# A second tile of each turn fetched by column copies on ScalarE in a graph layer

## The diff under test

A second tile of each dense chunk, the one before the last, no longer comes from the bursts. The table is also kept transposed in SBUF (64 features of two nodes in one column, two nodes a column), built during the mixed rounds from seven slabs. For each edge of the tile ScalarE copies one column, whose number is a register, with a scale of 0 or 1 for each partition that keeps the half of its node; TensorE then turns and folds the 128 columns by one product into the PSUM tile that holds the edge part. The burst that this frees picks a second tile of a main chunk (SPARE2), which GpSimd does not gather. The row transfers of the last tile are split 117 to 11 instead of 80 to 48. Their indices are shifted to byte addresses in advance and laid out so that each of nine batches (before: eight) starts at a line of 64 bytes; row numbers and column numbers of ScalarE share a line. The blocks of q are all fetched at the end instead of four of five earlier, since their place now holds the transposed table.

```diff
...
-SPARE = 1
-BATCHES = 8
-SP_ROWS = 80
+SPARE, SPARE2 = 1, 9
+SP_ROWS = 117
 ACT_ROWS = P - SP_ROWS
-SP_PARTS, ACT_PARTS = 4, 2
+SP_PARTS = 4
+BATCHES = 9
+LINE = 16
+LIST = BATCHES * LINE
+
+
+def portions(n):
+    ends = [n * i // BATCHES for i in range(BATCHES + 1)]
+    return [(ends[i], ends[i + 1]) for i in range(BATCHES)]
+
+
+SP_AT, COLS_AT = portions(SP_ROWS), portions(P)
+ACT_AT = []
+for first, end in COLS_AT:
+    taken = ACT_AT[-1][1] if ACT_AT else 0
+    ACT_AT.append((taken, min(ACT_ROWS, taken + LINE - (end - first))))
+assert ACT_AT[-1][1] == ACT_ROWS
...
+        table_T = sb("table_T", [P, COLS])
+        raw = table_T[:, COLS - RAW * T * H:COLS]
...
         FAR = bass.ds((T - 1) * H, H)
-
-        def row_values(engine, rows_list, i, n):
+        GAP = bass.ds((T - 2) * H, H)
+
+        def registers(engine, values, top):
             _, found = nc.values_load_multi_w_load_instructions(
-                rows_list[0:1, i * n:(i + 1) * n], engines=bass.OrderedEngineSet([engine]), min_val=0, max_val=N - 1,
+                values, engines=bass.OrderedEngineSet([engine]), min_val=0, max_val=top,
                 skip_runtime_bounds_check_because="src names a node")
             return found
+
+        def row_at(row):
+            return table_bytes[bass.ds(row, 4 * H)]
+
+        def slot_row(e):
+            return rows[e:e + 1, SLOTS, FAR].bitcast(U8)
...
             def load_list(b):
-                sp.dma_start(sp_list[:], far_row[bass.ds(b, 1), 0:SP_ROWS]).then_inc(sp_list_landed, 16)
+                sp.dma_start(sp_list[:], lists_dram[bass.ds(b, 1), 0:LIST]).then_inc(sp_list_landed, 16)
+
+            def load_parity(b, first=False):
+                if not first:
+                    sp.wait_ge(cols_ready, BATCHES * b)
+                for half in range(2):
+                    sp.dma_start(parity[half * H:half * H + H, :],
+                                 parity_dram[bass.ds(b, 1), half * P:half * P + P].broadcast_to([H, P])).then_inc(
+                                     parity_landed, 16)
 
             def fetch_rows(b, i, first=False):
-                n = SP_ROWS // BATCHES
+                lo, hi = SP_AT[i]
                 if i == 0:
                     sp.wait_ge(sp_list_landed, 16 * b + 16)
                     if not first:
                         sp.wait_ge(msg_ready, super_chunk(b - 1, TURN) + 1)
                     sp.nop(nofuse=True)
-                for j, row in enumerate(row_values(mybir.EngineType.SP, sp_list, i, n)):
-                    e = i * n + j
-                    sp.dma_start(rows[e:e + 1, SLOTS, FAR], table[bass.ds(row, 1), :]).then_inc(
-                        sp_far_landed[i * SP_PARTS // BATCHES], 16)
+                for j, row in enumerate(registers(mybir.EngineType.SP, sp_list[0:1, i * LINE:i * LINE + hi - lo], LAST_ROW)):
+                    sp.dma_start(slot_row(lo + j), row_at(row)).then_inc(sp_far_landed[i * SP_PARTS // BATCHES], 16)
...
+            def load_slab(u):
+                if not isinstance(u, int) or u > 0:
+                    sp.wait_ge(slab_turned, u)
+                sp.dma_start(sq[:, 0:PER * H].rearrange("p (r h) -> p r h", h=H),
+                             by_low[:, bass.ds(u * PER, PER), :]).then_inc(slab_landed, 16)
...
+                    if d == 0:
+                        fetch_rows(s, BATCHES - 1)
+                    if d == 1 and not last:
+                        load_parity(s + 1)
                     if not last and p > TURN:
                         fetch_rows(s + 1, p - TURN - 1)
...
+            for i in range(FB):
+                load_q(i)
...
+            gather(MAIN0 - 1, ring(MAIN0 - 1), T - 1, part2_landed)
+
+            def super_round(s, last=False):
                 for d in range(STEPS):
                     k = ring(MAIN0 + d)
                     if d == SPARE:
-                        gather(super_main(i, d), k, T - 1, part_landed)
+                        gather(super_main(s, d), k, T - 1, part_landed)
+                    elif d == SPARE2 and not last:
+                        gather(super_main(s, d), k, T - 1, part2_landed)
                     else:
-                        gather(super_main(i, d), k, T, rows_landed[k])
+                        gather(super_main(s, d), k, T, rows_landed[k])
...
             def fetch_rows(b, i, first=False):
-                n = ACT_ROWS // BATCHES
+                (lo, hi), (col, end) = ACT_AT[i], COLS_AT[i]
                 if i == 0:
                     act.wait_ge(act_list_landed, 16 * b + 16)
+                    act.wait_ge(parity_landed, 32 * b + 32)
                     if not first:
                         act.wait_ge(msg_ready, super_chunk(b - 1, TURN) + 1)
+                        act.wait_ge(u_ready, super_chunk(b - 1, TURN) + 1)
                     act.nop(nofuse=True)
-                for j, row in enumerate(row_values(mybir.EngineType.Activation, act_list, i, n)):
-                    e = SP_ROWS + i * n + j
-                    nc.scalar.dma_start(rows[e:e + 1, SLOTS, FAR], table[bass.ds(row, 1), :]).then_inc(
-                        act_far_landed[i * ACT_PARTS // BATCHES], 16)
+                found = registers(mybir.EngineType.Activation, act_list[0:1, i * LINE:i * LINE + hi - lo + end - col], LAST_ROW)
+                for j, row in enumerate(found[0:hi - lo]):
+                    nc.scalar.dma_start(slot_row(SP_ROWS + lo + j), row_at(row)).then_inc(act_far_landed, 16)
+                for j, node in enumerate(found[hi - lo:]):
+                    e = col + j
+                    node = nc.s_assert_within(node, 0, COLS - 1, skip_runtime_bounds_check_because="src names a node")
+                    one = nc.scalar.activation(cols[:, e:e + 1], table_T[:, bass.ds(node, 1)], ACT.Copy,
+                                               scale=parity[:, e:e + 1])
+                one.then_inc(cols_ready, 1)
...
+            def copy_slab(u, i):
+                act.wait_ge(slab_turned, u + 1)
+                act.wait_ge(raw_h_ready, i)
+                nc.scalar.copy(table_T[:, bass.ds(u * (PER // 2) * P, PER // 2 * P)],
+                               ps_table_T[:, 0:PER // 2 * P]).then_inc(slab_copied, 1)
...
+            def dense_edge_part(b, at, far=True):
                 pe.wait_ge(edge_landed[SLOTS], 16 * b + (16 * RAW + 16))
-                nc.tensor.matmul(ps_edge[at][:, 0:T * H], edge[:, SLOTS, :], w_edge[:], start=True,
-                                 stop=True).then_inc(u_ready, 1)
+                if not far:
+                    nc.tensor.matmul(ps_edge[at][:, 0:T * H], edge[:, SLOTS, :], w_edge[:], start=True,
+                                     stop=True).then_inc(u_ready, 1)
+                    return
+                nc.tensor.matmul(ps_edge[at][:, 0:T * H], edge[:, SLOTS, :], w_edge[:], start=True, stop=False,
+                                 skip_group_check=True)
+                pe.wait_ge(cols_ready, BATCHES * b + BATCHES)
+                nc.tensor.matmul(ps_edge[at][:, GAP], cols[:], fold[:], start=False, stop=True,
+                                 skip_group_check=True).then_inc(u_ready, 1)
...
+            def turn_slab(u, i):
+                pe.wait_ge(slab_landed, 16 * u + 16)
+                pe.wait_ge(q_ready, i)
+                if not isinstance(u, int) or u > 0:
+                    pe.wait_ge(slab_copied, u)
+                for r in range(PER // 2):
+                    last = nc.tensor.transpose(ps_table_T[:, r * P:(r + 1) * P], sq[:, r * 2 * H:(r + 1) * 2 * H], ident[:])
+                last.then_inc(slab_turned, 1)
...
+                    elif d == 2 * T - 2 and not last:
+                        pick(s + 1, T - 2, ring(MAIN0 + SPARE2))
                     elif d is not None and d % 2 == 0:
                         pick(s + 1, d // 2 - 1)
+                    if d == 2 and not last:
+                        nc.vector.memset(rows[:, SLOTS, GAP], 0.0).then_inc(gap_zero, 1)
...
+            def far_lists():
+                nodes = cols[0:S + 1, :].bitcast(I32)
+                halves = parity[0:S + 1, :].bitcast(I32)
+                table_at = sq[0:S + 1, 0:P].bitcast(I32)
+
+                nc.vector.tensor_tensor(fold[:], ident[:, 0:H], ident[:, H:2 * H], ALU.add).then_inc(fold_ready, 1)
+                dve.wait_ge(far_landed, 32)
+                nc.vector.tensor_scalar(far_out, far_in, (4 * H).bit_length() - 1, None,
+                                        ALU.arith_shift_left).then_inc(far_step, 1)
+                nc.vector.tensor_scalar(halves, nodes, 1, (1 << 15) - P, ALU.arith_shift_right,
+                                        ALU.bitwise_and).then_inc(far_step, 1)
+                nc.vector.tensor_scalar(table_at, nodes, P - 1, None, ALU.bitwise_and).then_inc(far_step, 1)
+                dve.wait_ge(far_step, 3)
+                nc.vector.tensor_tensor(table_at, table_at, halves, ALU.bitwise_or).then_inc(far_step, 1)
```

(171 more changed lines are left out.)

51 lines of the change are left out of this document (30 added, 21 removed).

## What the kernel has to compute

```python
h = jnp.maximum(_layernorm(x, axis=-1), 0.0)
# _L0_gnn_ref(h, edge_attr_16, edge_index, ...):
src_feat = node_features[src]
msg = jnp.concatenate([src_feat, edge_features], axis=-1)
msg = jax.nn.gelu(msg @ W1 + b1)
msg = msg @ W2 + b2
agg = jax.ops.segment_sum(msg, dst, num_segments=node_features.shape[0])
upd = jnp.concatenate([node_features, agg], axis=-1)
h = upd @ W3 + b3
# layer norm with scale and bias, gelu, and the sum with node_features
x = x + h
```

## Baseline

| what | value |
|---|---|
| time, median of 3 runs | 3628.46 us (3628.07 to 3629.28) |
| time of the profiled execution | 3635.98 us |
| its span in the trace | 3634.2 us |
| mean granted TensorE clock | 0.912 |
| TensorE busy (PE) | 3115.4 us, 86% |
| GpSimd busy (POOL) | 2694.1 us, 74% |
| VectorE busy (DVE) | 1737.7 us, 48% |
| ScalarE busy (ACT) | 502.2 us, 14% |

### Profiler output for the unedited kernel

One profiled execution on the slowest core, in us unless ns is written; L12 is line 12 of the kernel. 1 busy time (PEld: TensorE's weight loads), 2 busy tenths in 40 slices (PEclk: granted clock), 3 DMA queues, 4 the chain that ended last, 5 costly groups with the idle time before them and its releaser, 6 DMA issues.

```text
span 3634.2 us, 89792 instructions
## 1 busy us (share of the span) xinstructions
PE 3115.4 (86%) x18766; PEld 1825.6 (50%) x18767; DVE 1737.7 (48%) x3706; ACT 502.2 (14%) x1294; POOL 2694.1 (74%) x2845
## 2 busy tenths in 40 slices
PE   3566698989899999998998989898989898989896
PEld 2344454545455555555555545454555555545455
DVE  5533344445454444444545444444444444444455
ACT  3321111111111111111111111111111111111112
POOL 7777777777777777777777777777777777777771
PEclk8655699999999999999999999999999999999995
DMA  7222311111111121212111111111111111211112
GB/s 212 69 62 61 74 41 40 40 41 38 42 38 43 38 43 38 42 39 41 39 41 39 41 39 41 40 41 40 41 40 41 39 41 40 41 40 38 43 37 45
DMA packets 194835, 171.55 MB, mean 47 GB/s; under 512 B 72561, under 2 KB 135489, under 8 KB 194174
## 3 DMA queue, kind: packets, MB, share of 16 engines
q0 software_dynamic: 90960, 95.79, 14.0%
q1 hardware_dynamic: 98693, 72.73, 7.4%
q10 hardware_dynamic: 4902, 0.63, 0.1%
HBM read 152.74 MB, written 16.14 MB: 46 GB/s over the span
## 4 chain that ended last, share of the span: by engine, by line
POOL 61%; issue 23%; PE 8%; DVE 2%; DMA 2%; DVEq 2%; POOLq 1%; ACT 1%; ACTq 0%
POOL rows L556 59%; PE psum L872 4%; POOL raw L545 1%; PE psum L853 1%; DMA rows<-table,idx 1%; PE psum L933 1%; DVEq L1098 1%; DVE hot L1078 0%; DVE region L1143 0%; DVEq L1095 0%; PE psum L821 0%; DMA raw<-in_x,side_all 0%; PE psum L813 0%; POOLq L553 0%; DVE rows L1063 0%
## 5 line engine op out<-in xcount | busy, mean ns | idle before, releaser
L556 POOL DMA_INDIRECT rows<-table,idx x2770 | 2632.4, 950 | 845.2 <-issue 836.9
L872 PE MATMUL psum<-region 128*128 128x448 bf16 x10710 | 2175.3, 360 | 9.9 <-issue 9.9
L872 PEld LDWEIGHTS psum<-region 128*128 128x128 bf16 x10710 | 1058.7, 100 | 1102.4 <-issue 207.9
L853 PE MATMUL psum<-hot,msg 128*65 128x64 f32 x6250 | 528.0, 237 | 359.5 <-DVE hot L1078 357.7
L853 PEld LDWEIGHTS psum<-hot,msg 128*65 128x65 f32 x6250 | 493.3, 150 | 533.4 <-DVE hot L1078 472.2
L1078 DVE TENSOR_TENSOR hot<-dst_all,psum 128x320 f32<-128x320 f32 x625 | 304.7, 487 | 743.6 <-issue 743.6
L667 ACT ACTIVATE msg<-rows 128x320 f32<-128x320 f32 x564 | 265.5, 471 | 2774.4 <-DVE rows L1063 2345.8
L1143 DVE TENSOR_TENSOR region<-region,psum 128x896 bf16<-128x896 int32 x510 | 551.3, 1081 | 5.7 <-issue 0.4
L1063 DVE TENSOR_TENSOR rows<-rows,psum 128x320 f32<-128x320 f32 x514 | 249.0, 484 | 622.4 <-DMA rows<-table,idx 604.6
L813 PE MATMUL psum<-w_edge,edge 81*128 81x320 f32 x1128 | 460.1, 491 | 42.2 <-issue 41.9
L1092 DVE TENSOR_TENSOR sums_all<-sums_all,psum 65x64 f32 x625 | 135.8, 217 | 320.9 <-PE psum L853 312.8
(11 more groups left out here) (142 smaller groups left out, 505.5 us busy)
## 6 DMA issues: line engine op xcount, KB each, us to landing
rows<-table SPq DMA_DIRECT2D x4000, 0.2 KB
rows<-table,idx POOLq DMA_INDIRECT x2770
rows<-table ACTq DMA_DIRECT2D x2400, 0.2 KB
edge<-in_edge_t SPq DMA_DIRECT2D x564, 40.0 KB
region<-key_dram SPq DMA_DIRECT2D x51, 256.0 KB
region<-key_dram SPq DMA_DIRECT2D x51, 64.0 KB, 2.9
region<-table SPq DMA_DIRECT2D x7, 448.0 KB
hT_dram<-hT SPq DMA_DIRECT2D x10, 312.5 KB, 3.4
```

The source lines that it names most:

```text
L556: nc.gpsimd.indirect_dma_start(out=rows[:, k, t * H:(t + 1) * H], out_offset=None, in_=table[0:N, :], in_offset=bass.IndirectOffsetOnAxis( ...
L853: last = nc.tensor.matmul(ps_seg[0:H + 1, 0:W], msg[:, at, t, :], hot[:, t, :], start=(t == 0), stop=(t == T - 1))
L872: last = nc.tensor.matmul(ps_dense[t][:, 0:G * H], lane_hot[half][:, a - lo, :], lanes[:, a, piece, :], start=(a == 0 and piece == 0), sto ...
```

## On the chip

Change in run time: +1.7%.

The kernel became slower: 3,689.36 us (3,687.34 to 3,690.53) against 3,628.27 us, a ratio of 1.0168 with a 95% interval of 1.015 to 1.0185. The profiled execution took 3,690.53 us, its span is 3,688.8 us, the mean granted TensorE clock 0.893.

A forecast was written before the change was run, and what follows sets the result against it. The prediction took GpSimd's gathers to bound every turn of the long stage, before and after. From 3,628.5 us it took 62.6 for 50 gathers and added 6, giving 3,572 us, range 3,560 to 3,710.

The forecast's parts named there:

- One gather less a turn: GpSimd in the long stage: one gather fewer in each of 50 turns, at 1.25 us each, saves 62.6 us.
- The table's turning: First stage: the added turning of the table lies under the gathers there; no time of its own was named.
- The sync engine needs 56 us a turn: Sync engine, each turn: 117 rows 37 us, nine loads 12, eleven edge transfers with waits about 7; 56, below 60.
- the 2.47 us of its second kind of index read: Sync engine: an aligned index load ends 1.34 us after the edge transfer before it, another 2.47 us.
- The strongest way to the other side: Sync engine sets the turn instead of GpSimd: 66 us, 4.5 more in 50 turns, about 3,850 us; slower overall 0.31.
- the row keeps its 0.4 us: Sync engine: each of 117 row transfers stays at 0.4 us instead of falling to the estimated 0.32 us.
- ScalarE and TensorE have room: Each turn: ScalarE's 128 column copies, some 25 us, fit into 60; TensorE's some 5 us spare absorbs product and waits.
- The last stage costs 5 us more: End of the kernel: the last blocks of q, all fetched there now, may cost 5 us.

## Looking back

### Why the prediction was wrong

**One gather less a turn is worth about 62 us on GpSimd: right, as far as GpSimd sets the turn.** A turn of 48 gathers was forecast at 60.1 us. With five rows moved from the sync engine to ScalarE and everything else as in the change, the kernel took 3,564.95 us, at 802 gathers in 1,000 us; the forecast total had been 3,572 us. The table's turning, put at nothing, took nothing that shows: GpSimd got through 403 of its instructions in the first 500 us before and 404 after.

**The sync engine needs 56 us a turn, "still below 60": wrong, and this is the step that failed.** It needs 62.5 us, waits for nobody, and sets the turn. The terms that the sum had were right: 117 rows at 0.32 us, nine reads of indices at 1.30 us and eleven edge transfers (ten at 0.58 us and that of the dense chunk at 0.6) give 55.6 us. What it lacked were two things. Small transfers that the change adds or keeps (two of parity, two of keys, a list) take 3.3 us. And 3.5 us a turn are stops in which the queue waits for nothing but its own instructions: 2.43 us behind the loop's jump back, and three stops of 0.35 to 0.39 us. By this sum, either one left out would have brought the turn under the 60.0 us of GpSimd. (One reading in the prediction is off without consequence: the 2.47 us of its second kind of index read are counted from a key transfer, not from an edge transfer.)

**The main cause of the slowdown is thus the sync engine's issuing, with the fetching of its loop's instructions as a part that alone decides the sign.** With the loop written out seven turns at a time, and every transfer and computation the same, the kernel took 3,569.76 us instead of 3,689.36, within 3 us of the forecast, and with 158 instruction packets instead of 270. With 40 of its 117 row transfers left out, at all 128 column copies, it took 3,564.07 us. The Trainium skill, "Runtime: NRT & Kernel Launch", section on instruction fetch mechanics, says that a taken branch to an instruction outside the window that is held forces a fetch before execution goes on; the trace agrees, with 2.43 us behind the jump and 240 packets that are there in the changed kernel and absent, with the stop, where five rows were moved. The packets alone do not make the stop: the kernel before fetched 267 of them, and only 0.20 us passed behind its jump. Why it did not stop there is open. Its sync engine also had about 5 us a turn to spare, waiting for TensorE.

**The strongest way to the other side, "the row keeps its 0.4 us" and the sync engine sets a turn of 66 us: right engine, wrong reason.** A row fell to 0.32 us, just the estimate. The engine named did set the time, through terms that neither sum had, and the loss is 1.2 us a turn and not 4.5. A chance of 0.31 for slower was low for a sum that stood at 56 of 60 us and left whole transfers of the diff out.

**ScalarE and TensorE have room: right.** Column copies follow each other 0.19 us apart (14 in 2.70 us), though one lasts 0.28. With 105 of the 128 copies of a turn left out the kernel took 3,693.68 us, no faster. With five rows moved, TensorE waited for the last columns at most 1.9 us at a time, once a turn, and GpSimd kept its pace.

**The last stage costs 5 us more: not seen.** The sum takes 6 us for it, one more than the prediction names, without a reason. From the first reduction of the last stage to the end there are 60.8 us before and 59.4 after, by these rows of the two timelines and the spans of 3,634.2 and 3,688.8 us:

```profile
3573.41 1.49 DVE L1328 TENSOR_REDUCE var<-sq 125x20 f32<-125x1280 f32 x1 [1.34 <-ACT sq L745]
```

```profile
3629.41 1.49 DVE L1505 TENSOR_REDUCE var<-sq 125x20 f32<-125x1280 f32 x1 [1.34 <-ACT sq L852]
```

What stays open is the exact rule by which the loop is held or fetched, and when fetching stops the queue. With five rows moved, the loop ran with 30 packets; 40 waits more at the end of its body (3,661.28 us), or 16 instructions once ahead of it (3,587.01 us), brought the 240 packets and the stop back. So neither the length of the body alone nor the place of its start alone decides. A border for the place of its end would fit both; it was not measured.

### What to carry to other kernels

An engine that only issues transfers shows no busy time, so before work is moved to it, add up its turn from the timeline of its queue, transfer by transfer, with every small one and every gap, and compare that with the turn of the engine that sets the pace now. Look at the gap behind the jump of its loop too: a changed body can stop there where the old one did not (here 0.20 us before, 2.4 to 2.7 after, at the same number of instruction packets), so the gap of the old kernel does not vouch for the new one. Where the sum comes as close to the pace as here, 56 of 60 us, a small shift of work (five rows of 117) or fewer jumps can decide the sign.

### What the runs showed of the hardware that was not expected

- In the kernel with five rows moved, sixteen instructions ahead of a loop, executed once, cost 22 us in all (3,587.01 against 3,564.95 us): they moved a loop of the sync engine from held (30 instruction packets) to fetched in each of its 48 jumps back (270 packets), with 3.40 us behind the jump in the turn shown.
- As many packets can come with a stop or without: 267 packets with 0.20 us behind the jump in the kernel before, 270 packets with 2.39 to 2.70 us in the changed one.
- In the kernel with five rows moved, reading 12 indices into registers took 1.08 us from the edge transfer before to the first row, reading 13 took 1.31 us; four more bytes cost 0.23 us. The load itself lasted 0.72 us for 8 indices (with 40 row transfers left out), 0.95 for 12 and 1.16 for 13: the thirteenth cost about as much as the four before it.
